# Moving one PSUM copy behind the Silu on ScalarE, and re-placing TensorE's filler matmuls

## The chip, the cores and the metric

The kernel runs on one core of one Trainium2 chip. The metric is the device time in microseconds; three runs of the kernel before gave a median of 1587.88 us (1585.14 to 1592.72). The engines are named as the profile does: PE (TensorE; PEld is its weight load), DVE (VectorE), ACT (ScalarE), POOL (GpSimd) and SP (SyncE, which issues all DMAs).

## The reference

The input is x of shape (4, 64, 64, 64): four images, 64 x 64 tokens of 64 channels. Three parts are computed one after the other.

```python
h = tok(x)                       # window attention: 8x8 windows, 8 heads of 8, 2D rotary, projection
h = h + mamba(layernorm(h))      # rms norm, in_proj, 4-tap causal conv, silu,
                                 # delta = softplus(x_branch @ projDelta_w.T + projDelta_b)
                                 # h_t = exp(delta*A) * h_{t-1} + (x_branch*delta) * B_t ; y_t = sum_n h_t * C_t
                                 # (y + x_branch*D) * silu(z) @ out_proj_w.T + residual
h = h + moe(layernorm(h))        # router (32 hidden, 6 experts, top 2), 3-layer experts of 64
```

The recurrence runs over the 4096 tokens of an image, with 128 channels times 16 states.

## The kernel before, in words

**Chunks.** The 16384 tokens are cut into 16 chunks of 1024 (`NCH`). The recurrence of a chunk is 32 scans of 128 partitions by 512 columns on DVE (`L1057`): 16 groups of 8 channels x 16 states, for two halves of the chunk. One scan is one **slot**, n = 0 to 31 (`SLOTS`), and the whole kernel is written in slots: every engine runs `body(c, odd)` for c = -3 to 17, loops over the 32 slots, and in each slot issues the small pieces of work that belong to it.

**Software pipeline.** While chunk c is in its recurrence, chunk c+3 (slots 8 to 31) and c+2 (slots 0 to 7) is in attention, chunk c+2 in the projection and first norm, chunk c+1 in the conv, Silu and softplus, and chunk c-1 (c-2 in the first slots) in the experts. Nothing schedules at run time: each engine executes its list in the order written, and waits on semaphores.

**The work of a slot.** ACT computes the decay, exp(delta*A), of the slot two later (`decay`, L792) into one of two PSUM banks; it waits for the scan that used the bank. DVE scans (`L1057`), and in every second slot multiplies the input by B (`feed`, L1047). POOL multiplies the state by C (`weigh`, L1279); PE sums over states every fourth slot (`collect`, L450).

**The places that the change touches.**

- *ACT, slot 9.* After the decay of slot 11, chunk c+1's Silu (L907, 128 x 2048) needs another table set: `tables("silu_and_others")` before it, `tables("natural_log_exp_and_others")` behind it (both L782 in the profile). Between the first load and the Silu stands `project(c+2, 9)`: the copy of the transposed attention output from PSUM into `attT` (L785; the profile calls the tile `sq`, whose memory it shares). Behind the second load stand the three small operations of the second norm of chunk c-1 (`inv_root`, L841, L842, L845), then slot 10's decay.
- *PE, slots 9 to 12.* Slot 9: the transposes (L522) that the copy reads. Slot 11: key and query products (L470), then `project_on` (L529), which waits for the copy, then the first softplus product (L616, `d0`), which waits for the Silu. Slot 12: transposes of the second norm's output (L642), which wait for POOL (`fsq`, L1269) and for DVE's reading of L529; then `d1` (L616).
- *DVE, slot 11.* `hid` (L1108) reads the projection, and stands ahead of the scan of slot 12.
- *PE, fillers.* `keep_busy` (L440) issues bf16 matmuls of zeros into the y bank, adding nothing to it, `FILLERS[n]` of them at the start of slot n. They wait for nothing and nothing waits for them; each is one 128 x 512 matmul.
- *PE and DVE, slots 23 to 29.* `weights` (L685, PE) fills a single bank with one expert's weight, and DVE multiplies by it (L1146), six times in turn; the third layer (L726) follows.

Of the kernel before, what the change touches and what calls it, by code (L numbers as in the profile page):

```python
# [84 lines left out]
      "T": [19, 20, 22, 23, 25, 26, 28, 29], "P": [21, 21, 24, 24, 27, 27, 30, 30]}  # L85


FILLERS = {16: 3, 17: 2, 23: 4, 24: 4, 25: 2}


SOFT = (15, 16, 17, 18, 19, 20, 21, 22)
# [30 lines left out]
def tower(nc, x, packed, select, out):  # L122
    with ExitStack() as ctx:
# [112 lines left out]
        def col(name, a=0, b=None):  # L236
            lo, hi = COL[name]
            lo2, hi2 = lo + a, hi if b is None else lo + b
            if lo >= N_KEPT:
                return once[:, lo2 - N_KEPT:hi2 - N_KEPT]  # L240
            return wts[:, lo2:hi2]
# [46 lines left out]
        def past(k):  # L288

            return k >= 0  # L290
# [5 lines left out]
        def has(k):  # L296

            return 0 <= k < NCH

        def ahead(c, n, k):  # L300

            at = (c, n + k) if n + k < SLOTS else (c + 1, n + k - SLOTS)
            return at if has(at[0]) else None

        def attention_at(c, n):


            return (c + 3, n - 8) if n >= 8 else (c + 2, n + 24)
# [117 lines left out]
        def _(pe):  # L426
# [10 lines left out]
            def keep_busy(n):  # L437

                for _ in range(FILLERS.get(n, 0)):
                    pe.matmul(y_ps[:, :], zeros[:, :], top_sel[:, 0:8, :], start=False, stop=True, skip_group_check=True)  # L440
# [339 lines left out]
        def _(act):  # L780
            def tables(name):
                act.preload_act_table_set(name)  # L782

            def copy(out_, in_):
                return act.activation(out_, in_, ACT.Copy)  # L785

            def decay(k, n):
                g = group(n)
                act.wait_ge(dl_in[n % 4].sem, dl_in[n % 4].at(k, 16 * (n // 4) + 16))
                if n > 1 or past(k - 1):  # L790
                    act.wait_ge(scanned.sem, scanned.at(k, n - 1))
                act.activation(decay_ps[n % 2][:, :], dl[:, n % 4, :], ACT.Exp, scale=a_neg[:, g:g + 1])\  # L792
                   .then_inc(decayed.sem, 1)

            def values_out(k, s):
                if s == 18:
                    use = A["top"]
                    act.wait_ge(use.filled, use.full(k))
                    for hp in range(4):
                        last = act.activation(top_row[0:64, hp, :], use.bank[0:64, 0:128], ACT.Copy, scale=top_mask[0:64, hp:hp + 1])  # L800
                    last.then_inc(use.drained, 1)
                for w in range(NW):
                    if s == AT["P"][w] + 1:
                        use = A[f"P{w}"]
                        act.wait_ge(use.filled, use.full(k))
                        if w == 0 and past(k - 1):
                            act.wait_ge(att_ready.sem, att_ready.at(k - 1, 1))
                        copy(pv[:, w, :, :], use.bank[:, 0:72].rearrange("p (h c) -> p h c", h=HEADS)).then_inc(use.drained, 1)
                for w in range(NW):
                    if s == AT["T"][w] + 1:  # L810
                        use = A[f"T{w}"]
                        act.wait_ge(use.filled, use.full(k))
                        act.activation(probsT[:, w % 2, :], use.bank[:, :], ACT.Exp, scale=SCALE).then_inc(use.drained, 1)  # L813
# [17 lines left out]
            def project(k, n):  # L831
                if n == 9:
                    use = O["oT"]
                    act.wait_ge(use.filled, use.full(k))
                    if past(k - 1):
                        act.wait_ge(O["proj"].filled, O["proj"].full(k - 1))
                    copy(attT[:, :], use.bank[:, :]).then_inc(use.drained, 1)
# [65 lines left out]

            def soften(k, q, n):
                if n == 9:
                    act.wait_ge(Bk["z1"].drained, Bk["z1"].empty(k))
                    act.activation(xz[:, q, :, :], xz[:, q, :, :], ACT.Silu).then_inc(silu_ready.sem, 1)  # L907
                    tables("natural_log_exp_and_others")
                if n == 13:
                    act.wait_ge(Bk["d1"].drained, Bk["d1"].empty(k))  # L910
                    act.activation(ex_d[:, :], ex_d[:, :], ACT.Exp, scale=-1.0).then_inc(soft_act.sem, 1)
                    act.wait_ge(soft_act.sem, soft_act.at(k, 1))
                    act.activation(ln_d[:, :], ex_d[:, :], ACT.Ln, bias=1.0).then_inc(soft_act.sem, 1)

            def second(k, q, n):
                if n == 1:
                    rep(k, "c1", 1)
                if n in (4, 20):
                    skip(k, q, n // 20)
# [40 lines left out]
            def route(k, n):  # L960
                if n == 16:
                    act.wait_ge(route_pool.sem, route_pool.at(k, 1))
                    act.activation(rt[:, 2, :, :], rt[:, 1, :, :], ACT.Exp).then_inc(route_act.sem, 1)
                    act.activation(rt[:, 3, :, :], rt[:, 1, :, :], ACT.Relu, scale=1e34, bias=1.0).then_inc(route_act.sem, 1)
                if n == 19:
                    act.wait_ge(route_pool.sem, route_pool.at(k, 5))
                    act.activation(rt[:, 13, :, :], rt[:, 8, :, :], ACT.Relu, scale=1e38, bias=1.0).then_inc(route_act.sem, 1)
                    act.wait_ge(route_pool.sem, route_pool.at(k, 7))
                    act.activation(st_f[:, 14, :], st_f[:, 13, :], ACT.Exp).then_inc(route_act.sem, 1)

            def layers(k, n):
                name = LAYERS_ACT.get(n)
                if name:
                    what, e = name.split("_")
                    e = int(e)
                    for s, use in enumerate((F[name], G[name])):
                        act.wait_ge(use.filled, use.full(k))
                        if what == "h1":
                            act.activation(e1[:, s, :], use.bank[:, :], ACT.Relu, bias=col("eb1", e, e + 1))\  # L979
                               .then_inc(use.drained, 1)  # L980
                        else:
                            bias = eb2_x[:, e:e + 1] if s else col("eb2", e, e + 1)
                            act.activation(ew[:, EP * s + e, :], use.bank[:, :], ACT.Relu, bias=bias).then_inc(use.drained, 1)  # L983

            def heads(k, s):

                if 6 <= s < 10:
                    for h in (2 * s - 12, 2 * s - 11):
                        if h == 0:
                            act.wait_ge(roped.sem, roped.at(k, 1))  # L990
                        act.activation(k_heads[:, :, h, :], rot[:, 1, :].rearrange("p (w j) -> p w j", w=NW), ACT.Copy,  # L991
                                       scale=col("headmask", h, h + 1)).then_inc(heads_act.sem, 1)

            def body(c, odd):
                for n in range(SLOTS):
                    k, s = attention_at(c, n)
                    if has(c - 1):
                        layers(c - 1, n)
                        route(c - 1, n)
                    far = ahead(c, n, 2)  # L1000
                    if far:
                        decay(*far)
                    if has(k):
                        values_out(k, s)
                    if has(c + 1) and n == 9:
                        tables("silu_and_others")
                    if has(c + 2):
                        project(c + 2, n)
                    if has(c + 1):
                        soften(c + 1, 1 - odd, n)  # L1010
                    if has(c):
                        second(c, odd, n)
                    if has(c - 1):
                        experts(c - 1, n)
                    if has(c - 2):
                        experts(c - 2, SLOTS + n)
                    if has(k):
                        attend(k, s)
                        heads(k, s)
                    if has(c + 1):  # L1020
                        prepare(c + 1, 1 - odd, n)
                    if has(c + 2):
                        normalize(c + 2, n)
# [9 lines left out]
            act.wait_ge(setup_dve, 13)  # L1033
            copy(top_sel[:, :, :], top_few[:, :].unsqueeze(2).to_broadcast([128, 2 * NW, 64])).then_inc(setup_act, 1)
            rounds(body)

        @block.vector
# [495 lines left out]
```

## Time and profile before

| | before |
|---|---|
| median of 3 runs | 1587.88 us (1585.14 to 1592.72) |
| the profiled execution | 1587.88 us |
| its span | 1586.1 us |
| mean granted TensorE clock | 0.884 |
| PE busy | 1170.9 us (74%) |
| DVE busy | 1234.6 us (78%) |
| ACT busy | 1032.6 us (65%) |
| POOL busy | 1108.7 us (70%) |

No engine is busy throughout: DVE is the busiest, with 78% of the span. The granted clock is 1.00 (2.4 GHz) or 0.50 (1.2 GHz) in every stretch; 0.884 is the mean of the two over the span. The profile's chain of waits covers only the end of the program, so the steady chunks are read from the timeline and from busy times of chosen stretches.

### The profile page before, as it was taken

The page shows a single profiled execution, that of the slowest core. Times are in us where ns is not written, and L with a number is a line of the kernel's source. Part 1 is how long each engine was busy: PE and PEld are TensorE (multiplying, and loading weights), DVE is VectorE, ACT ScalarE, POOL GpSimd, SP SyncE. Part 2 cuts the span into 40 slices and gives each one's busy share as a digit, 9 for nine tenths or more (in the row PEclk, how much of TensorE's full clock was granted, in tenths as well). Part 3 has the DMA queues.
Part 4 walks back from the last instruction along what each step waited for, and adds up shares of the span by engine and source line. Part 5 has one row for each costly group of instructions (what it writes and reads, how often), then busy time and mean ns, then how long its engine had stood idle before and what let it go on. Part 6 is the DMA issues. An engine that isn't in the chain of part 4 may idle for free. (4 is left out here: it accounts for less than half of the span.)

```text
span 1586.1 us, 25729 instructions
## 1 busy us (share of the span) xinstructions
PE 1170.9 (74%) x7941; PEld 554.2 (35%) x8036; DVE 1234.6 (78%) x1341; ACT 1032.6 (65%) x1973; POOL 1108.7 (70%) x1540
## 2 busy tenths in 40 slices
PE   3765868787868787887869687878878696666655
PEld 1441525252525334252525252342525252212121
DVE  1112798898989798988988897979988888879841
ACT  2245767778685868677776868686867857473521
POOL 2014597878777787868787788868786877877630
PEclk9967979899999899999999999998999997878765
DMA  2002797797868778777878787877877786979810
GB/s 73 2 14 71 201 259 205 209 246 193 244 186 250 185 230 218 216 204 211 230 201 231 182 251 193 246 194 215 224 212 212 194 228 199 247 202 261 225 39 7
DMA packets 205984, 301.64 MB, mean 190 GB/s; under 512 B 70220, under 2 KB 70424, under 8 KB 205720
## 3 DMA queue, kind: packets, MB, share of 16 engines
q1 hardware_dynamic: 205848, 299.99, 68.9%
q8 instruction: 65, 1.06, 0.3%
q14 instruction: 71, 0.58, 0.2%
HBM read 274.75 MB, written 20.97 MB: 186 GB/s over the span
## 5 line engine op out<-in xcount | busy, mean ns | idle before, releaser
L1279 POOL TENSOR_TENSOR hc<-hs,c_rep 128x512 f32<-128x512 f32 x512 | 656.2, 1286 | 195.4 <-DVE hs L1057 195.4
L1057 DVE TENSOR_TENSOR_SCAN hs<-bank,state,xd 128x512 f32<-128x512 f32 x512 | 645.4, 1272 | 68.8 <-issue 56.2
L792 ACT ACTIVATE bank<-dl,a_neg 128x512 f32<-128x512 f32 x512 | 350.2, 686 | 211.4 <-DVE hs L1057 209.8
L1047 DVE TENSOR_TENSOR xd<-xd,bank 128x1024 f32<-128x1024 f32 x256 | 305.7, 1194 | 13.2 <-PE bank L435 6.7
L450 PE MATMUL bank<-hc,wts 128*32 128x512 f32 x1024 | 165.1, 703 | 4.4 <-POOL hc L1279 3.1
L560 PE MATMUL both<-q_diag,k_heads 128*128 128x128 f32 x1024 | 151.5, 297 | 15.2 <-issue 8.5
L560 PEld LDWEIGHTS both<-q_diag,k_heads 128*128 128x128 f32 x1024 | 152.2, 213 | 10.6 <-issue 5.0
L1078 DVE TENSOR_REDUCE neg_max<-both 128x16 f32<-128x1024 f32 x64 | 77.1, 1204 | 74.7 <-PE both L548 74.7
L548 PE MATMUL both<-k_heads,q_diag 64*64 64x512 f32 x512 | 83.1, 722 | 52.5 <-ACT k_heads L991 27.0
L717 PE MATMUL bank<-e,wts 64*64 64x512 f32 x384 | 69.2, 796 | 66.0 <-ACT e L979 66.0
L685 PE MATMUL bank<-wT,w_sel 128*128 128x512 f32 x96 | 52.8, 550 | 63.0 <-DVE ew L1146 61.9
L813 ACT ACTIVATE probsT<-both 128x512 f32<-128x512 f32 x128 | 75.3, 588 | 34.5 <-PE both L560 34.2
L979 ACT ACTIVATE e<-bank,wts 128x512 f32<-128x512 f32 x96 | 60.8, 684 | 39.9 <-PE bank L706 39.6
L573 PEld LDWEIGHTS both<-v_diag,probsT 128*64 128x64 f32 x2048 | 68.1, 138 | 50.5 <-issue 37.1
L706 PE MATMUL bank<-fT,wts 64*128 64x512 f32 x192 | 65.4, 760 | 26.0 <-ACT ew L983 24.4
L573 PE MATMUL both<-v_diag,probsT 128*64 128x18 f32 x2048 | 75.9, 213 | 11.6 <-ACT probsT L813 11.5
L991 ACT ACTIVATE k_heads<-rot,wts 128x512 f32<-128x512 f32 x128 | 84.0, 712 | 0.4
L616 PE MATMUL bank<-xz,wts 128*128 128x512 f32 x128 | 72.4, 650 | 9.7 <-ACT xz L907 5.5
L1146 DVE TENSOR_TENSOR ew<-ew,bank 128x512 f32<-128x512 f32 x96 | 64.2, 669 | 17.4 <-PE bank L685 17.4
L440 PE MATMUL bank<-top_sel,zeros 128*128 128x512 bf16 x208 | 67.0, 428 | 4.2 <-issue 3.5
L470 PE MATMUL both<-xT,wts 64*64 64x512 f32 x256 | 37.5, 655 | 36.7 <-ACT xT L785 19.0
L1299 POOL TENSOR_TENSOR att<-pv,rec 128x512 f32<-128x512 f32 x16 | 17.2, 1078 | 66.9 <-DVE rec L1099 66.9
(170 smaller groups left out, 2097.8 us busy)
## 6 DMA issues: line engine op xcount, KB each, us to landing
xd<-xdel_rows SPq DMA_DIRECT2D x512, 256.0 KB, 4.7
dl<-delta_rows SPq DMA_DIRECT2D x512, 256.0 KB, 4.4
delta_rows<-delta SPq DMA_DIRECT2D x16, 512.0 KB, 3.3
xdel_rows<-xdel SPq DMA_DIRECT2D x16, 512.0 KB, 3.2
xin<-in_x_dram SPq DMA_DIRECT2D x32, 128.0 KB, 3.3
q_diag<-rot SPq DMA_DIRECT2D x64, 64.0 KB, 3.9
out_dram<-res SPq DMA_DIRECT2D x256, 16.0 KB
wts<-in_packed_dram SPq DMA_DIRECT2D x1, 1528.5 KB, 6.7
```

What stands on the lines that cost most here:

```text
L450: last = pe.matmul(y_ps[32 * g:32 * g + 32, :], col("y_sel", 32 * i, 32 * i + 32), hc[:, n % 8, :], start=False, stop=True, skip_group_che ...
L548: last = pe.matmul(use.bank[to:to + 64, :], q_diag[p, w + odd, to:to + 64], k_heads[p, w + odd, :, :], start=True, stop=True)
L560: last = pe.matmul(use.bank[:, 128 * hp:128 * hp + 128], k_heads[:, w, 2 * hp:2 * hp + 2, :], q_diag[:, w, :], start=False, stop=True, ski ...
L573: last = pe.matmul(use.bank[64 * par:64 * par + 64, 18 * hp:18 * hp + 18], probsT[:, w % 2, 128 * hp + 64 * (par ^ w % 2):128 * hp + 64 * ...
L616: pe.matmul(use.bank[:, :], col(wt), xz[:, q, h, :], start=True, stop=True).then_inc(use.filled, 1)
L792: act.activation(decay_ps[n % 2][:, :], dl[:, n % 4, :], ACT.Exp, scale=a_neg[:, g:g + 1])\
L813: act.activation(probsT[:, w % 2, :], use.bank[:, :], ACT.Exp, scale=SCALE).then_inc(use.drained, 1)
L991: act.activation(k_heads[:, :, h, :], rot[:, 1, :].rearrange("p (w j) -> p w j", w=NW), ACT.Copy, scale=col("headmask", h, h + 1)).then_in ...
L1047: dve.tensor_tensor(pair, pair, b_ps[:, :].unsqueeze(1).to_broadcast([128, 2, BAND]), ALU.mult)\
L1057: dve.tensor_tensor_scan(hs[:, n % 4, :], decay_ps[n % 2][:, :], xd[:, n % 8, :], state[:, g:g + 1], ALU.mult, ALU.add).then_inc(scanned.s ...
L1078: dve.tensor_reduce(neg_max[:, w:w + 2, :], both[:, :, :].rearrange("p b (h j) -> p b h j", h=HEADS), X_AXIS, ALU.max, negate=True).then_i ...
L1279: pool.tensor_tensor(hc[:, n % 8, :], hs[:, n % 4, :], c_rep[:, BAND * h:BAND * h + BAND], ALU.mult)\
```

## The change

Two calls move on ACT, and the table of fillers on PE changes.

```diff
-FILLERS = {16: 3, 17: 2, 23: 4, 24: 4, 25: 2}
+FILLERS = {13: 3, 14: 3, 16: 3, 17: 2}
 ...
             def soften(k, q, n):
                 if n == 9:
+                    tables("silu_and_others")
                     act.wait_ge(Bk["z1"].drained, Bk["z1"].empty(k))
                     act.activation(xz[:, q, :, :], xz[:, q, :, :], ACT.Silu).then_inc(silu_ready.sem, 1)
                     tables("natural_log_exp_and_others")
 ...
                     if has(k):
                         values_out(k, s)
-                    if has(c + 1) and n == 9:
-                        tables("silu_and_others")
-                    if has(c + 2):
-                        project(c + 2, n)
                     if has(c + 1):
                         soften(c + 1, 1 - odd, n)
                     if has(c):
                         second(c, odd, n)
 ...
                     if has(k):
                         attend(k, s)
                         heads(k, s)
+                    if has(c + 2):
+                        project(c + 2, n)
                     if has(c + 1):
                         prepare(c + 1, 1 - odd, n)
```

On ACT, from the first table load of slot 9 to the decays of slots 10 and 11; `sq<-bank` is the moved copy, `xz<-xz` the Silu. Before:

```order
L782 ACT_TABLE_LOAD
L785 ACTIVATE sq<-bank 128x512
L907 ACTIVATE xz<-xz 128x2048
L782 ACT_TABLE_LOAD
L841 ACTIVATE st_f<-st_f,eps 128x8
L842 ACTIVATE st_f<-st_f,eps 128x8
L845 ACTIVATE st_f<-st_f 128x8
L792 ACTIVATE bank<-dl,a_neg 128x512 x2
```

The same stretch after the change:

```order
L782 ACT_TABLE_LOAD
L908 ACTIVATE xz<-xz 128x2048
L782 ACT_TABLE_LOAD
L841 ACTIVATE st_f<-st_f,eps 128x8
L842 ACTIVATE st_f<-st_f,eps 128x8
L845 ACTIVATE st_f<-st_f 128x8
L785 ACTIVATE sq<-bank 128x512
L792 ACTIVATE bank<-dl,a_neg 128x512 x2
```

The copy went from ahead of the Silu to behind the second load and the three small operations, still ahead of slot 10's decay.

On PE, slots 12 to 17 after the change, from the `d1` product on (`xz,wts`); before, the same rows stood there without the first two `L440` rows:

```order
L616 MATMUL bank<-xz,wts 128x512
L440 MATMUL bank<-top_sel,zeros 128x512 x3
L435 MATMUL bank<-xz,wts 128x512
L450 MATMUL bank<-hc,wts 32x512 x4
L647 MATMUL bank<-fT,wts 64x512
L502 MATMUL both<-wts,xT 64x64 x8
L440 MATMUL bank<-top_sel,zeros 128x512 x3
L652 MATMUL bank<-rw_2,ew 128x12 x4
L502 MATMUL both<-wts,xT 64x64 x8
```

Three fillers now stand behind `d1` and three ahead of the router's second product (L652).

On PE, slots 22 to 25 before, with the experts' weights (`wT,w_sel`) and the scores (`k_heads,q_diag`):

```order
L616 MATMUL bank<-xz,wts 128x512
L440 MATMUL bank<-top_sel,zeros 128x512 x4
L685 MATMUL bank<-wT,w_sel 128x512
L440 MATMUL bank<-top_sel,zeros 128x512 x4
L548 MATMUL both<-k_heads,q_diag 64x512 x4
L685 MATMUL bank<-wT,w_sel 128x512
L440 MATMUL bank<-top_sel,zeros 128x512 x2
L450 MATMUL bank<-hc,wts 32x512 x4
```

After the change the three `L440` rows are gone and the five others stand in the same order. The order on DVE, POOL and SP is the same in both kernels.

## Rows read from the trace of the kernel before

**Rows 1.** Busy time, three stretches: bounds, us, engines' busy (instructions), granted clock, DMA share, GB/s.

```profile
349.77:435.03 85.26, 66.59 (x500) 31.77 (x502) 76.84 (x83) 63.93 (x124) 68.78 (x96) 0.96 0.82 220
...
609.10:697.56 88.46, 69.73 (x500) 33.94 (x502) 76.88 (x83) 63.95 (x124) 69.03 (x96) 0.92 0.77 217
697.56:783.18 85.62, 67.74 (x500) 32.71 (x502) 76.83 (x83) 64.05 (x124) 68.56 (x95) 0.94 0.79 213
```

**Rows 2.** All instructions of line L1099, one per chunk.

```profile
L1099 DVE RECIPROCAL rec<-pv x16: 552/554/555, 68.5 to 1308.5; 128x64 f32<-128x64 f32 x16
```

**Rows 3.** Busy time of shorter stretches, columns as in rows 1.

```profile
663.70:667.10 3.40, 3.13 (x15) 1.71 (x17) 3.40 (x5) 1.16 (x3) 3.09 (x7) 1.00 0.85 255
684.20:691.00 6.80, 6.58 (x31) 4.84 (x31) 5.80 (x7) 4.23 (x11) 3.52 (x6) 0.50 0.88 222
752.50:755.90 3.40, 3.40 (x13) 2.57 (x15) 3.40 (x4) 1.17 (x2) 3.14 (x7) 0.50 0.98 234
769.40:776.20 6.80, 6.26 (x76) 5.58 (x79) 6.77 (x8) 5.92 (x15) 4.09 (x5) 1.00 0.99 247
721.80:728.60 6.80, 6.05 (x22) 1.18 (x22) 4.39 (x8) 5.79 (x12) 5.78 (x8) 0.50 0.60 164
```

**Rows 4.** Timeline of PE, slots 4 and 5: start us, us, what [idle before].

```profile
597.63 0.65 PE L573 MATMUL both<-v_diag,probsT 128*64 128x18 f32 x16 [0.49 <-ACT probsT L813]
682.84 0.65 PE L573 MATMUL both<-v_diag,probsT 128*64 128x18 f32 x16 [0.82 <-ACT probsT L813]
```

**Rows 5.** Timeline of ACT, slots 9 to 12.

```profile
700.87 1.28 ACT L782 ACT_TABLE_LOAD   x1
702.63 0.60 ACT L785 ACTIVATE sq<-bank 128x512 f32<-128x512 f32 x1 [0.48 <-PE bank L522]
703.13 1.90 ACT L907 ACTIVATE xz<-xz 128x2048 f32<-128x2048 f32 x1
...
706.34 0.30 ACT L841 ACTIVATE st_f<-st_f,eps 128x8 f32<-128x8 f32 x1
...
706.84 1.28 ACT L792 ACTIVATE bank<-dl,a_neg 128x512 f32<-128x512 f32 x2
708.06 0.67 ACT L899 ACTIVATE delta<-bank,wts 128x512 f32<-128x512 f32 x1
...
710.85 0.69 ACT L899 ACTIVATE delta<-bank,wts 128x512 f32<-128x512 f32 x1 [0.26 <-PE bank L616]
```

**Rows 6.** Timeline of PE, slots 11 to 14.

```profile
704.73 1.16 PE L529 MATMUL bank<-wts,sq 128*128 128x128 f32 x8
...
709.33 0.63 PE L642 MATMUL bank<-wts,fsq 128*128 128x128 f32 x4 [2.58 <-POOL fsq L1269]
709.79 1.02 PE L616 MATMUL bank<-xz,wts 128*128 128x512 f32 x2
...
715.39 1.06 PE L652 MATMUL bank<-rw,ew 64*128 64x12 f32 x8 [1.25 <-ACT ew L950]
```

**Rows 7.** Timeline of DVE, slots 11 to 15.

```profile
706.15 0.68 DVE L1108 TENSOR_TENSOR hid<-bank,h_bias 128x512 f32<-128x512 f32 x1
707.60 1.28 DVE L1057 TENSOR_TENSOR_SCAN hs<-bank,state,xd 128x512 f32<-128x512 f32 x1 [0.76 <-issue]
...
712.79 1.28 DVE L1057 TENSOR_TENSOR_SCAN hs<-bank,state,xd 128x512 f32<-128x512 f32 x1 [0.43 <-issue]
```

**Rows 8.** Timeline of PE, slots 23 and 24.

```profile
653.54 1.04 PE L440 MATMUL bank<-top_sel,zeros 128*128 128x512 bf16 x4
654.61 1.09 PE L548 MATMUL both<-k_heads,q_diag 64*64 64x512 f32 x8
658.01 0.49 PE L685 MATMUL bank<-wT,w_sel 128*128 128x512 f32 x1 [2.31 <-DVE ew L1146]
```

**Rows 9.** Timeline of PE: one group of matmuls at either clock.

```profile
689.33 1.89 PE L450 MATMUL bank<-hc,wts 128*32 128x512 f32 x8
...
711.60 1.06 PE L450 MATMUL bank<-hc,wts 128*32 128x512 f32 x8
```

## The prediction, made before the changed kernel ran

> **What bounds the kernel now.** I read first the page's busy shares and its row of granted clock. DVE is busy for 78% of the span, so no engine is the bound throughout, and the clock changes between its two levels all the time. So I took the steady part chunk by chunk: the time from one chunk's L1099 to the next, with the clock [rows 1]. Slot 8, where L1099 stands, is a fixed mark. The chunks alternate. One takes 88.46 us, the next 85.62 us, with the same DVE and ACT work to within 0.1 us. An earlier one took 85.26 us. Ten chunks lie between the L1099 at 435.03 [rows 1] and the last, at 1308.5 [rows 2]: 873.5 us, or 87.35 each. Against the undisturbed 85.26 that is 2.1 us a chunk, 21 us in all. The first thing to explain is that difference.
>
> Second, short stretches with their clock [rows 3]. In the long chunk PE runs at 1.2 GHz from 684.20 to 691.00 (slots 5 to 7), busy for 6.58 of 6.80 us, and DVE is busy for only 5.80. In the same slots of the next chunk (769.40 to 776.20) the clock is full, PE executes 76 matmuls instead of 31, and DVE is busy for 6.77. This one stretch separates the long chunk from the short one. What PE did before it fell: it waited 0.82 us for ACT's probsT, where in the short chunk it waited 0.49 [rows 4]. So tenths of a microsecond of PE idle time decide about some three.
>
> Third, what goes ahead of either kind. Before the quiet slots 5 to 7 at 769, the clock was low at slots 27 and 28 (752.50 to 755.90), and PE was busy in all of its 3.40 us. Before the disturbed slots at 684 it was full there (663.70 to 667.10), and PE was idle for a part [rows 3]. A PE that comes late out of a low stretch has its work packed closer in slots 3 and 4, and the clock holds there. One late in its queue costs little: the short chunk with that stretch takes 85.62 against 85.26 without.
>
> All chunks also share a low stretch at slots 17 to 19 (721.80 to 728.60) [rows 3]. The fillers of slots 16 and 17, on either side of it, stay as they are.
>
> Fourth, the timelines around slot 11. The scan of slot 12 starts at 707.60 after 0.76 us of idle time [rows 7]. It wants slot 10's decay on ACT, which starts at 706.84 [rows 5].
>
> **The copy moves.** On ACT the load ends at 700.87 + 1.28 = 702.15. The copy then waits 0.48 us for PE's transposes and runs until the Silu starts at 703.13 [rows 5]. After the change the Silu starts at 702.15, ends at 704.05, the second load (1.28 like the first) ends at 705.35, and the three small operations take 706.84 - 706.34 = 0.50, to 705.85. The copy runs to 706.45, and the decay starts at about 706.35. The wait of 0.48 us has gone, and nothing else has become shorter.
>
> The reader of the copy is worse off. L529 started at 704.73 [rows 6]. It now starts at about 706.6, is done at 707.75, and `hid`, which ran at 706.15, runs at 707.75. Queued behind `hid` on DVE is the scan of slot 12. It starts 0.6 us after `hid`, at 708.35 instead of 707.60: 0.75 us later. Queued behind L529 on PE is `d0`, which ends at about 708.6, and ACT's reading of it moves from 708.06 to 708.65, by 0.6 us.
>
> How much of this lasts? POOL gets the norm's factors 1.0 us earlier. So L642, which waited 2.58 us for POOL, is released not by POOL at 708.35 but by `hid`, at about 708.5, and `d1` ends at 709.95 instead of 710.81 [rows 6]. ACT no longer waits the 0.26 us for it at 710.85 [rows 5], and the small idle times around take up another 0.1 to 0.2. The scan of slot 15, which waited 0.43 us at 712.79 [rows 7], absorbs most of DVE's delay. What reaches slot 16 is about 0.6 - 0.26 - 0.2 = 0.15 us. The bounds are -0.48 (all of the removed wait kept) and +0.75 (all of DVE's delay kept). I take +0.15, since both late chains meet idle time that the rows show. In 14 chunks that would be 2 us by itself; the ends are -7 and +10 us.
>
> **The six new fillers.** Four fillers take 1.04 us [rows 8], so three take 0.8. In slot 14 they stand ahead of L652, which waits 1.25 us for ACT [rows 6]. In slot 13 they stand between `d1` (done at 709.95) and a product that wants DVE's feed after scan 12, at 708.35 + 1.2 + 1.2 = 710.75. Both places hide them. Cost: nothing. If that cover were gone it would be 1.6 us a chunk, up to 26 us in 16 chunks.
>
> **The ten removed fillers.** At slots 23 to 25 nothing waits for them. After the four of slot 24 PE runs L548 (1.09 us) and is idle for 2.31 us until DVE has multiplied [rows 8]. Without fillers PE has 1.09 us of work between about 653.7 and 658.0. I expect the clock to fall there in every chunk: that leaves PE idle for far longer than the 0.82 us at which it fell in rows 4. The price is bounded from below by nothing: DVE's feed, maxima and multiplications keep it busy there, and PE has 2.31 us to give. Above it is bounded by what slots 5 to 7 cost, 88.46 - 85.62 = 2.84 us. The nearest row is the low stretch at slots 27 and 28, whose chunk is 85.62 - 85.26 = 0.36 us longer. I take 0.1 us, because half of that stretch already has the idle time to catch up in. Under a low clock the same group takes 1.89 us instead of 1.06 [rows 9]; a chain of four such groups fits into the idle time of those slots.
>
> The gain is indirect. After a low stretch at slots 24 to 27 PE comes late into the next chunk, as the short chunks do now, and the small delays of the first part act the same way. So the stretch at slots 5 to 7 should not come in most chunks.
>
> **The sum.** Nine of the ten chunks at 85.26 + 0.15 = 85.4, and one, in the settling, at 88.5: 857.1 us instead of 873.5, so -16.4. The span goes from 1586.1 to about 1569.7. The profiled execution took 1.8 us more than its span and is itself the median of the three runs, 1587.88, so the time is about 1571 us.
>
> **Rivals.** (B) The alternation stays. For it: the fall hangs on 0.33 us of PE idle time [rows 4], and +0.15 us may not be enough; the low stretch at 24 to 27 may be caught up with before slot 3. Then the time is 1587.9 + 14 x 0.15 = 1590 us.
>
> (C) Slower. Where L529 ran at 704.73, PE now waits until 706.6 for the copy. If the clock falls there, `d0`, L642 and `d1` (1.0, 0.6, 1.0 us) run at 1.2 GHz and, by the ratio of rows 9, take 0.8 + 0.5 + 0.8 = 2.1 us more, on the chain from the Silu to the scan of slot 15. In 14 chunks that is 29 us: 1601 us beside the gain above, 1617 without it. It decides from 1.2 us a chunk on. Against it: PE's new wait is 1.8 us long, while the 2.58 us wait behind it goes, and the new fillers stand right behind `d1`.
>
> A sentence on C from the notes: the Trainium skill ("TensorE: Matmul & The Clock Gate", Part 4: PE-mode transpose) holds that transposes don't count as PE activity for the clock as other matmuls do. L522 and L642, on both sides of the new wait, are transposes, so by it C is likelier than the busy times alone say; rows 6 cannot settle it, as the clock was full there.
>
> (D) The phase shifts so far that the stretch at slots 17 to 19 goes as well in some chunks. PE's groups there would save 0.8 us each by rows 9, three in a row 2.5 us. In half of the chunks that is 18 us more: 1553 us. Against it: the layers' products there wait for ACT, whose order is unchanged.
>
> **The numbers.** The forecast has 0.45 (its own range 1560 to 1580), D 0.1, B 0.23, C 0.22. What a measurement of this kernel can tell from no change is about 0.5%, 8 us; D and the forecast are faster, C slower: 0.55, 0.23, 0.22. The range is 1553 to 1603: it leaves out C without the gain, and what is below D.
>
> **What would show it.** Right: L1099 to L1099 about 85.4 us nearly throughout; full clock at slots 5 to 7; a low stretch at slots 24 to 27 in every chunk; the Silu 1.28 us after the start of its table load, where 2.26 us lie between them now; `hid` 1.6 us later against the chunk's mark; scan 12 0.7 us later, scan 16 0.1 to 0.2. Wrong: long chunks as before (B); granted clock 0.50 around slots 12 to 14, with `d0` or `d1` taking 1.9 us (C); an idle DVE at slots 25 to 28 in front of L1146, which would price the missing fillers higher than I did.

## The result, and the profile after

The changed kernel takes 1611.45 us (median of 4 runs, 1610.56 to 1614.32); the kernel before took 1588.43 us beside it. The ratio is 1.016 (95% interval 1.0138 to 1.0181): slower, where faster was forecast. Against the sum of the prediction, 1571, that is 40 us. The profiled execution took 1613.73 us with a span of 1611.9.

The page of the changed kernel first, its span and its busy times:

```profile
span 1611.9 us, 25696 instructions
PE 1214.2 (75%) x7972; PEld 558.6 (35%) x7972; DVE 1240.2 (77%) x1341; ACT 1033.2 (64%) x1973; POOL 1107.6 (69%) x1540
```

DVE, ACT and POOL have the same work as before to within 6 us, while PE is busy 43 us longer with four fillers less in each chunk (six new, ten gone). PE's work has become slower, not more: the mean granted clock fell from 0.884 to 0.851.

Two steady chunks from one L1098 (L1099 before) to the next, and then short stretches; the columns are those of [rows 1]:

```profile
529.34:617.99 88.65, 71.94 (x502) 33.58 (x498) 77.32 (x84) 63.99 (x124) 68.78 (x96) 0.88 0.74 208
617.99:706.83 88.84, 72.01 (x502) 33.58 (x498) 77.73 (x83) 63.97 (x124) 68.73 (x96) 0.88 0.75 211
...
604.50:611.30 6.80, 5.98 (x75) 4.95 (x73) 6.77 (x8) 5.87 (x15) 4.09 (x5) 1.00 0.87 233
626.90:630.30 3.40, 3.37 (x10) 2.39 (x11) 1.25 (x2) 1.17 (x2) 1.63 (x4) 0.50 0.38 125
667.90:678.10 10.20, 9.18 (x23) 3.00 (x24) 8.90 (x11) 3.71 (x10) 8.46 (x15) 0.50 0.87 251
```

The alternation of [rows 1] has gone, and from 441 us on every chunk but one (85.92 us) is now long. The third row is slots 4 to 7: full clock, DVE busy all the time, as in the short chunks of [rows 3]. That part of the forecast came. The fourth row is slots 11 and 12: 1.2 GHz, with DVE busy for only 1.25 of 3.40 us. The fifth begins in slot 24 and lasts 10.2 us. In the clock's row the first kind of stretch (slots 5 to 7) is missing in chunks 2 to 7, 11 and 12, the second (from slot 11 on) is there in all of chunks 3 to 9, 11 and 12, and the third in all of them.

Around slot 11 of the fourth row, PE and then DVE:

```profile
626.93 2.08 PE L529 MATMUL bank<-wts,sq 128*128 128x128 f32 x8 [1.71 <-ACT sq L785]
628.80 1.78 PE L616 MATMUL bank<-xz,wts 128*128 128x512 f32 x2
```

```profile
629.05 0.69 DVE L1107 TENSOR_TENSOR hid<-bank,h_bias 128x512 f32<-128x512 f32 x1 [2.39 <-PE bank L529]
```

L529 waits 1.71 us for the moved copy and then takes 2.08 us, where it took 1.16 before [rows 6], and `hid` waits 2.39 us for it.

Whom DVE waited for (engine and line, released by: total us, times, longest), before and after. Before:

```profile
DVE ew L1146 <- PE bank L685: 17.4, 11, 7.8
DVE hid L1108 <- PE bank L529: 0.5, 1, 0.5
```

After:

```profile
DVE ew L1145 <- PE bank L685: 37.6, 34, 7.8
DVE hid L1107 <- PE bank L529: 33.4, 15, 5.1
```

Two waits of DVE grew by 20 and 33 us: the one for the experts' weights at slots 26 and 27, and the one for the projection at slot 11. To see how much of a wait remains as time, I took the length of each slot, from the start of its scan to the start of the next, as a mean over chunks 2 to 12. Slot 11 grew by 1.4 us, slots 14 and 15 by 0.4, slots 26 and 27 by 1.4, while slots 5 and 7 shrank by 0.95 and slot 19 by 0.4. With small differences elsewhere that is 1.7 us a chunk.

### The profile page after: what moved, and what is told of

Its sections match the earlier page's. It is cut to its first block, busy times and chain, and to the rows that moved or that the text cites. A ratio compares the mean times of both kernels' runs of the same rounds, so it can differ in the third digit from the quotient of the medians.

```text
span 1611.9 us, 25696 instructions
## 1 busy us (share of the span) xinstructions
PE 1214.2 (75%) x7972; PEld 558.6 (35%) x7972; DVE 1240.2 (77%) x1341; ACT 1033.2 (64%) x1973; POOL 1107.6 (69%) x1540
## 4 chain that ended last, share of the span: by engine, by line
PE 35%; ACT 16%; DVE 13%; issue 10%; POOL 10%; DVEq 0%; POOLq 0%; ACTq 0%
DVE hs L1056 7%; POOL hc L1278 6%; PE bank L450 5%; PE bank L717 3%; ACT bank L792 3%; PE bank L616 2%; DVE xd L1046 2%; ACT L782 2%; ACT e L980 2%; PE bank L706 2%; PE both L560 2%; ACT k_heads L992 2%; PE bank L630 2%; PE bank L440 2%; PE bank L685 2%
## 5 line engine op out<-in xcount | busy, mean ns | idle before, releaser
L450 PE MATMUL bank<-hc,wts 128*32 128x512 f32 x1024 | 166.8, 711 | 3.2 <-POOL hc L1278 2.0
L685 PE MATMUL bank<-wT,w_sel 128*128 128x512 f32 x96 | 63.1, 657 | 55.3 <-DVE ew L1145 43.2
L616 PE MATMUL bank<-xz,wts 128*128 128x512 f32 x128 | 81.9, 728 | 18.6 <-ACT ex_d L900 13.8
L1145 DVE TENSOR_TENSOR ew<-ew,bank 128x512 f32<-128x512 f32 x96 | 65.1, 678 | 37.6 <-PE bank L685 37.6
L706 PE MATMUL bank<-fT,wts 64*128 64x512 f32 x192 | 61.5, 719 | 26.2 <-ACT ew L984 25.0
L685 PEld LDWEIGHTS bank<-wT,w_sel 128*128 128x128 f32 x96 | 23.6, 246 | 138.6 <-issue 72.7
L726 PE MATMUL bank<-ew,wts 128*64 128x512 f32 x96 | 70.7, 828 | 0.9 <-DVE ew L1145 0.9
L726 PE MATMUL bank<-ew,ew_x 128*64 128x512 f32 x96 | 70.7, 828 | 0.0
```

Of the source, the lines that this page charges most:

```text
L450: last = pe.matmul(y_ps[32 * g:32 * g + 32, :], col("y_sel", 32 * i, 32 * i + 32), hc[:, n % 8, :], start=False, stop=True, skip_group_che ...
L616: pe.matmul(use.bank[:, :], col(wt), xz[:, q, h, :], start=True, stop=True).then_inc(use.filled, 1)
L685: pe.matmul(use.bank[:, :], w_sel[:, j, :], wT[:, :], start=True, stop=True)\
L726: last = pe.matmul(use.bank[64 * s:64 * s + 64, :], w3, ew[:, EP * s + e, :], start=False, stop=True, skip_group_check=True)
```

## Experiments

Fifteen kernels ran. The kernel before was timed beside each set, with medians from 1587.6 to 1589.9 us. "Moves" is the change on ACT.

| run | ACT | fillers (slot: number) | other | us | ratio (95%) |
|---|---|---|---|---|---|
| changed | moves | 13: 3, 14: 3, 16: 3, 17: 2 | | 1611.5 | 1.016 (1.014 to 1.018) |
| e1 | moves | as before | | 1580.6 | 0.996 (0.994 to 0.999) |
| e2 | before | as changed | | 1605.8 | 1.012 (1.009 to 1.016) |
| e3 | moves | changed + 23: 4, 24: 4, 25: 2 | | 1581.9 | 0.994 (0.991 to 0.997) |
| e4 | before | before, 16: 14 | | 1576.9 | 0.993 (0.990 to 0.996) |
| e5 | moves | changed + 24: 4 | | 1574.4 | 0.992 (0.989 to 0.994) |
| e6 | moves | as changed | 7 ahead of L529 | 1595.3 | 1.004 (1.002 to 1.006) |
| e7 | moves | before, 16: 14 | | 1593.4 | 1.003 (1.001 to 1.005) |
| e8 | before | as before | 3 ahead of slot 3's transposes | 1566.6 | 0.987 (0.983 to 0.992) |
| e9 | moves | as before | as e8 | 1574.4 | 0.992 (0.989 to 0.995) |
| e10 | before | before, 16: 14 | as e8 | 1570.4 | 0.990 (0.986 to 0.993) |
| e11 | before | 16: 3, 17: 2, 24: 4 | | 1569.1 | 0.989 (0.985 to 0.993) |
| e12 | before | 16: 3, 17: 2 | | 1592.0 | 1.003 (1.001 to 1.005) |
| e13 | moves | 16: 3, 17: 2 | | 1610.4 | 1.013 (1.010 to 1.016) |
| e14 | before | 16: 3, 17: 2, 24: 4 | as e8 | 1563.5 | 0.985 (0.981 to 0.989) |
| e15 | moves | 16: 3, 17: 2, 24: 4 | | 1576.6 | 0.992 (0.989 to 0.995) |

### The change in its two parts: e1, e2, e3

e1 is the changed kernel with the old table:

```diff
-FILLERS = {13: 3, 14: 3, 16: 3, 17: 2}
+FILLERS = {16: 3, 17: 2, 23: 4, 24: 4, 25: 2}
```

> Only the two calls on ACT are moved; the fillers stay at slots 16, 17, 23, 24 and 25. Theory M (the late copy is the cost: PE waits for it, the clock falls at slot 11, and hid and d0 come late): slot 11 takes 5.5 us or more instead of 4.15 in most chunks, slots 26 and 27 are as before (3.0 and 1.8 us), and the time is about 1605 to 1612 us. Theory F (the missing late fillers are the cost): the slots 26 and 27 are as before and the time is 1588 us within 4.

Measured: 1580.6 us, faster than before, so theory M falls; theory F has the slots right, but the time is 3 us below its range. In the profile `hid` waits for the late projection, as the prediction said, with the clock full:

```profile
789.62 1.16 PE L529 MATMUL bank<-wts,sq 128*128 128x128 f32 x8 [1.71 <-ACT sq L785]
790.62 1.02 PE L616 MATMUL bank<-xz,wts 128*128 128x512 f32 x2
```

```profile
790.82 0.69 DVE L1107 TENSOR_TENSOR hid<-bank,h_bias 128x512 f32<-128x512 f32 x1 [1.47 <-PE bank L529]
791.43 1.27 DVE L1056 TENSOR_TENSOR_SCAN hs<-bank,state,xd 128x512 f32<-128x512 f32 x1
```

Slot 11 is 0.74 us longer than in the kernel before and slot 14 0.45 shorter, so 0.3 us remains. The chunks by L1098 to L1098 show what that does (the last long one, the short one behind it, and a later one):

```profile
521.44:610.33 88.89, 70.65 (x500) 34.66 (x502) 76.78 (x83) 63.94 (x124) 68.76 (x95) 0.90 0.77 211
610.33:695.45 85.12, 67.67 (x500) 31.78 (x502) 77.00 (x83) 63.92 (x124) 68.56 (x95) 0.94 0.77 214
...
865.96:951.27 85.31, 67.50 (x500) 31.86 (x502) 76.99 (x83) 63.94 (x124) 68.76 (x96) 0.94 0.81 222
```

From 610 us on there is no long chunk: eight in a row take between 85.12 and 85.34 us. So with the old table the moves are enough to keep slots 5 to 7 quiet there.

e2 is the reverse, the new table with ACT's old order:

```diff
-FILLERS = {16: 3, 17: 2, 23: 4, 24: 4, 25: 2}
+FILLERS = {13: 3, 14: 3, 16: 3, 17: 2}
```

> Only the table of fillers is changed; ACT's order is the one before. Theory F: a stretch of 1.2 GHz at slots 24 to 27 in every chunk, slots 26 and 27 together 1.3 us longer, slot 11 as before (4.15 us), and the time 1605 to 1612 us. Theory M: PE catches up, 1588 us within 4. If both are partly right, both kernels lie near 1600.

Measured: 1605.8 us, so theory F holds in the main. Slots 26 and 27 are 1.4 us longer than before, and slots 14 and 15 too, by 1.4 us, which neither theory had. Slots 5 to 7 are quiet in ten of the twelve chunks 1 to 12, so the table alone brings that too.

e3 has the moves and all fillers, old and new.

> The changed kernel with the fillers of slots 23 to 25 put back, so fillers at 13, 14, 16, 17, 23, 24 and 25. Theory M: about as slow as the changed kernel, 1605 to 1612 us. Theory F: 1588 us or, if slots 5 to 7 stay quiet, down to 1575. Additive: some 17 us (13 chunks by 1.3) below the changed kernel, 1594.

Measured: 1581.9 us, but its runs lie between 1564.7 and 1601.1, the widest spread of all. The time lies where theory F has it, and it says that the late fillers are worth about 30 us with the moves and the six others present. The execution in its profile is the longest of the ten, and there the low stretch at slots 5 to 7 stays in nine of twelve chunks. So the moves do not make these slots quiet every time.

### Which of the ten: e5 and e11

e5 puts four of the ten back into the changed kernel:

```diff
-FILLERS = {13: 3, 14: 3, 16: 3, 17: 2}
+FILLERS = {13: 3, 14: 3, 16: 3, 17: 2, 24: 4}
```

> The changed kernel with four of the ten removed fillers put back, those at the start of slot 24, which stand in PE's longest idle time there. Theory F1 (what counts is whether PE goes idle long enough for the clock to fall): the low stretch at slots 24 to 28 goes or starts later, slots 26 and 27 fall from 4.8 + 1.4 us towards the 4.8 of before in sum, 16 us less than the changed kernel or more, 1580 to 1597 us. Theory F2 (all ten are needed): still low at slots 24 to 28, 1605 to 1612 us.

Measured: 1574.4 us, below the range of theory F1. Four matmuls of zeros in each chunk are worth 37 us. Slots 26 and 27 lose all of their 1.4 us, as F1 has it. What it did not have is that the low stretch at slot 11 goes as well: slot 11 is 0.67 us longer than before instead of 1.38. The chunk, from L1098 to L1098, and the two halves of slots 23 to 28:

```profile
693.00:778.36 85.36, 70.06 (x506) 32.87 (x502) 77.21 (x84) 64.07 (x124) 68.78 (x96) 0.92 0.80 219
...
651.80:658.60 6.80, 4.45 (x24) 1.32 (x24) 6.80 (x8) 2.70 (x5) 6.72 (x8) 1.00 0.86 260
658.60:665.40 6.80, 6.80 (x19) 3.13 (x17) 6.80 (x9) 2.85 (x10) 5.09 (x11) 0.50 0.94 277
```

The clock still falls in every chunk, from the second on for 6.8 us. But it falls at slot 25 and not at slot 24, and DVE does not lose a tenth of a microsecond: it is busy for 6.80 of 6.80. The timelines of PE tell the two apart. In e5, from the four fillers on:

```profile
652.09 1.04 PE L440 MATMUL bank<-top_sel,zeros 128*128 128x512 bf16 x4
653.17 1.09 PE L548 MATMUL both<-k_heads,q_diag 64*64 64x512 f32 x8
656.57 0.49 PE L685 MATMUL bank<-wT,w_sel 128*128 128x512 f32 x1 [2.31 <-DVE ew L1145]
656.99 1.07 PE L450 MATMUL bank<-hc,wts 128*32 128x512 f32 x8
657.99 1.51 PE L666 MATMUL bank<-wT,eb 24*128 24x512 f32 x2
659.47 0.79 PE L685 MATMUL bank<-wT,w_sel 128*128 128x512 f32 x1
```

In the changed kernel, the same work without them:

```profile
665.52 1.09 PE L548 MATMUL both<-k_heads,q_diag 64*64 64x512 f32 x8 [0.92 <-DVE neg_max L1077]
668.92 0.79 PE L685 MATMUL bank<-wT,w_sel 128*128 128x512 f32 x1 [2.31 <-DVE ew L1145]
669.65 1.94 PE L450 MATMUL bank<-hc,wts 128*32 128x512 f32 x8
671.51 2.07 PE L666 MATMUL bank<-wT,eb 24*128 24x512 f32 x2
673.51 0.80 PE L685 MATMUL bank<-wT,w_sel 128*128 128x512 f32 x1
```

And DVE there:

```profile
674.42 0.69 DVE L1145 TENSOR_TENSOR ew<-ew,bank 128x512 f32<-128x512 f32 x1 [0.34 <-PE bank L685]
675.02 1.28 DVE L1056 TENSOR_TENSOR_SCAN hs<-bank,state,xd 128x512 f32<-128x512 f32 x1
677.26 0.69 DVE L1145 TENSOR_TENSOR ew<-ew,bank 128x512 f32<-128x512 f32 x1 [0.96 <-PE bank L685]
```

From the first L685 to the next PE takes 2.90 us in e5 and 4.59 in the changed kernel. The difference is the first L685, L450 and part of L666 at half the clock. Without a wait, a DVE multiplication (L1145) comes 2.9 us after the one ahead of it. The one that needs the second L685 is late by 0.34 us, and the next by 0.96: 1.3 of the 1.4 us of slots 26 and 27. The 2.31 us that PE is idle here stand ahead of the first L685 in both kernels, and the slow groups behind it can't use them.

e11 is the kernel before with the same four only, six fillers less than it has:

```diff
-FILLERS = {16: 3, 17: 2, 23: 4, 24: 4, 25: 2}
+FILLERS = {16: 3, 17: 2, 24: 4}
```

> The kernel before with only four of its ten late fillers, those of slot 24 (and 3 in slot 16, 2 in 17). Theory F1: as in the changed kernel with these four, the low stretch begins at slot 25, costs slots 26 and 27 nothing and leaves slots 5 to 7 quiet: 1567 to 1575 us, faster than the kernel before. Theory F2: it is as good as the kernel before only, 1588 us.

Measured: 1569.1 us, with twelve chunks in a row of 85.28 to 85.34 us. Theory F1 holds, and here is what the forecast described: a low stretch at slots 25 to 28 in every chunk, and none at slots 5 to 7.

### The six new ones: e12, e13, e15

e12 is the kernel before with fillers at slots 16 and 17 only.

```diff
-FILLERS = {16: 3, 17: 2, 23: 4, 24: 4, 25: 2}
+FILLERS = {16: 3, 17: 2}
```

> The kernel before without any of its ten late fillers, and without the six new ones: fillers at slots 16 and 17 only. Against the table alone (1606 us) it tells what the six fillers of slots 13 and 14 do. If they do nothing: 1606 us within 4. If they hold the clock at slots 12 to 15, up to 1612 us and above; if they only take PE's time there, 1600 us or below.

Measured: 1592.0 us, 14 us below e2. With ACT's old order the six fillers cost something, which the prediction's price of nothing did not have. Whether that holds with the moves:

> The changed kernel without its six new fillers of slots 13 and 14. In ACT's order of before these six cost 14 us once the late ones were gone (1605.8 against 1592.0). Theory S (they cost by themselves, some 0.5 to 1 us a chunk at slots 14 and 15): 1597 to 1604 us here. Theory N (the prediction's price of nothing holds with the moves, since the moved copy relieves slots 14 and 15): 1608 to 1614 us.

e13 (the table of e12, ACT's order of the changed kernel): 1610.4 us beside 1611.5 with the six. And with the clock held at slot 24:

> ACT's moves, with the fillers of slots 16 and 17 and four at slot 24, without the six. Against the changed kernel with four at slot 24 (1574.4 us) it tells what the six cost where nothing else is disturbed: nothing (1572 to 1577) by theory N, 5 us or more less by theory S. Against the same fillers in the order of before (1569.1 us) it tells what the moves alone cost: 0.2 to 0.3 us a chunk, some 4 us, or nothing if the chunk of 85.3 us takes it up.

e15: 1576.6 us beside 1574.4 with the six. So in the order of the change the six cost nothing, as predicted, twice. In the old order they cost 14 us where the late ones are missing. How they do that is not settled: e2's slots 14 and 15 are 0.7 us longer than e12's, slot 19 is 0.6 us longer, and slots 5 and 7 are 0.5 us shorter, but e2 and e12 also differ in which chunks have low stretches at slots 12 to 15.

### Slot 11: e6

e6 adds seven fillers to the changed kernel, in the place where PE waits for the moved copy:

```diff
                     use = O["proj"]
+                    for _ in range(7 if has(k - 2) else 0):
+                        pe.matmul(y_ps[:, :], zeros[:, :], top_sel[:, 0:8, :], start=False, stop=True, skip_group_check=True)
                     fill(use, k)
```

> The changed kernel with seven fillers on PE directly ahead of the product that waits for the moved copy (L529), in PE's idle 1.7 us. Theory: of the 1.4 us that slot 11 takes more, 0.7 is the copy's lateness and stays, and the rest is the low clock and goes; slot 11 at 4.9 us, about 0.7 + 0.4 us a chunk less, 1597 us, if the low stretch at slots 24 to 28 stays. Rival (the fall at slot 11 only follows from the delay that the low stretch at slots 24 to 28 makes, and the saving there is given back elsewhere): slot 11 at 4.9 us, but the time 1608 to 1612 us.

Measured: 1595.3 us, 16 below the changed kernel. Slot 11 is 0.76 us longer than before instead of 1.38, just what the full clock leaves in e1; slots 26 and 27 stay 1.5 us longer. In e6's timeline the seven fillers stand where the wait was, and L529 (L531 here) has its full speed again:

```profile
622.07 1.69 PE L528 MATMUL bank<-top_sel,zeros 128*128 128x512 bf16 x7
623.85 1.16 PE L531 MATMUL bank<-wts,sq 128*128 128x128 f32 x8
```

Slots 14 and 15 are 0.9 us shorter than in the changed kernel and slot 19 is 0.6 us shorter, which together is more than the 0.6 us that slot 11 gives. The theory holds: in the changed kernel the clock at slot 11 is a cost of its own. By the medians the account with e5 closes: of the 37 us that the four fillers at slot 24 are worth, 16 are won here, and the 21 left are 14 chunks by the 1.5 us of slots 26 and 27.

It is not the moves alone that make the clock fall there. L529's wait is 1.7 us in most chunks of e1 and e5 too. Low stretches that begin at slots 11 to 13 are found, in chunks 1 to 12, as follows. The changed kernel, e2, e12 and e13, which have no late fillers, have ten or eleven of them. e6, with none either but seven at slot 11, has no such stretch. The kernels with late fillers and 3 in slot 16 have none or one. With 14 in slot 16 (e4, e7, e10) there are six in each, although the late fillers are there too. At slot 11 itself they begin only in kernels with the moves.

### What the tenths at slot 3 are worth: e8, and e9, e14

e8 tests the first reading of the prediction by itself, with ACT and the table as before:

```diff
                         use = Bk[f"n{i2}"]
                         fill(use, k)
+                        for _ in range(3 if i2 == 0 else 0):
+                            pe.matmul(use.bank[:, :], zeros[:, :], top_sel[:, 0:8, :], start=True, stop=True)
```

> The kernel before with three fillers in slot 3, ahead of the transposes of the first norm, written to the bank that these use next. They fill part of the 0.5 to 0.8 us in which PE waits for probsT. Theory A (those tenths decide the fall of the clock at slots 5 to 7, and that is what makes every second chunk long): full clock at slots 5 to 7 in all steady chunks, 85.3 to 85.6 us each, 1570 us within 4. Rival (PE is late by as much and the fall only moves): the alternation stays, 1588 us or above.

Measured: 1566.6 us, ratio 0.987. Where PE waited for probsT by [rows 4], e8's timeline of PE has:

```profile
671.28 0.81 PE L584 MATMUL bank<-top_sel,zeros 128*128 128x512 bf16 x3
671.92 0.60 PE L587 MATMUL bank<-wts,sq 128*64 128x128 f32 x4
672.45 0.65 PE L573 MATMUL both<-v_diag,probsT 128*64 128x18 f32 x16
673.28 0.65 PE L573 MATMUL both<-v_diag,probsT 128*64 128x18 f32 x16 [0.18 <-ACT probsT L815]
```

The three fillers turned most of the idle time into work, and the chunks (two in a row):

```profile
599.55:684.74 85.19, 68.02 (x509) 32.08 (x505) 76.74 (x83) 63.94 (x124) 68.78 (x96) 0.96 0.81 221
684.74:770.25 85.51, 68.84 (x509) 32.88 (x505) 76.83 (x84) 64.06 (x124) 68.75 (x96) 0.94 0.80 220
```

No steady chunk is long. Theory A holds: filling those tenths takes 23 us off the kernel before by the medians (1589.9 beside it). In four chunks of e8 the low stretch at slots 27 and 28 is still there; it was not needed for the quiet.

e9 adds the moves to e8.

> Both moves of ACT, the fillers of before, and the three fillers in slot 3 of the run e8. The moves alone reached chunks of 85.3 us from the seventh chunk on; with slot 3 held they should have them from the second on, so the two gains are one and the same: 1566 to 1572 us. If the moves bring something of their own, below 1563.

Measured: 1574.4 us, a little above the expected range and 8 above e8, so the moves bring nothing beyond the quiet slots 5 to 7. e11 and e15 say the same: 1569.1 without the moves, 1576.6 with them. Both pairs point to a cost of the moves, of 5 to 8 us, but their ratios' intervals overlap, so it is not shown.

e14 is e8 with the table of e11.

> The kernel before with fillers at 16, 17 and four at 24 only, and the three of slot 3 ahead of the norm's transposes. Both parts reach the same chunk of 85.3 us by themselves, so together they should save only the first long chunk as well: 1564 to 1569 us. If the low stretch at slots 25 to 28 and the fillers of slot 3 add up: below 1560.

Measured: 1563.5 us, ratio 0.985 (0.981 to 0.989). It is the lowest median of all, below both kernels; the interval of e8 overlaps with it. As expected the two parts do not add up, since both end in the same chunk of 85.3 us.

### The stretch at slots 17 to 19: e4, e7, e10

e4 fills PE's idle time in slot 16:

```diff
-FILLERS = {16: 3, 17: 2, 23: 4, 24: 4, 25: 2}
+FILLERS = {16: 14, 17: 2, 23: 4, 24: 4, 25: 2}
```

> The kernel before with 14 fillers in slot 16 instead of 3: they fill PE's idle 3.7 us there, in which the clock falls in every chunk. Theory C (the clock, not the waiting, is what slots 17 to 19 cost): full clock at slots 17 to 19, slot 19 at 3 us instead of 5.3, and 20 to 40 us less, 1550 to 1568 us. Rival (the stretch is bound by ACT's order, and fillers only delay PE): no change within 4 us, or 0.5 us a chunk slower.

Measured: 1576.9 us, between the ranges of the two theories. The stretch at slots 17 to 19 is gone (in four chunks one of slots 16 and 17 stands in its place), and slot 19 is 1.2 us shorter, but low stretches appear at slots 13 to 15 and 24 to 26 that were not there. e7 (moves, 14 in slot 16) and e10 (e8, 14 in slot 16):

> Both moves of ACT with the fillers of before, but 14 in slot 16. If the two gains add up (7 us for the moves alone, 11 us for the 14 fillers): 1570 us. If the later copy and the earlier layers disturb each other (low clock at slots 11 to 15 in most chunks): 1577 to 1585 us.

> The kernel before with the three fillers in slot 3 and 14 in slot 16. If slots 5 to 7 and 17 to 19 both keep the full clock: chunks of about 83 to 84.5 us, 1545 to 1560 us. If the stretches of low clock only move to slots 11 to 15 and 24 to 28, as they did in part with 14 fillers alone: 1566 us or above.

Measured: 1593.4 and 1570.4 us. e7 is slower than either theory had it, and e10 is as its second one says. Neither gain adds to the other: the stretch at slots 17 to 19 is gone or shrunk to slots 16 and 17 in both, and low stretches at slots 11 to 15 and 24 to 28 are there in its place. That the fillers shift the work, and so bring these, fits but is not shown step by step.

## Why the prediction was wrong, step by step

**What bounds the kernel: right.** The alternation and its cause, tenths of PE idle time ahead of slot 5, were read from [rows 1, 3, 4], and e8 shows it: three fillers there and every steady chunk is short, 23 us less, where the prediction set out from a difference of 21.

**The copy moves: right by themselves.** Predicted: `hid` 1.6 us later against the chunk's mark, slot 12's scan 0.75 us later, most of it taken up by slot 15. Measured with the moves alone: `hid` 1.5 us later, slot 11 longer by 0.74 us, slot 14 shorter by 0.45, 0.3 us left where 0.15 was taken. In the changed kernel `hid` is 2.5 us later, as the clock falls there.

**The six new fillers: right in this kernel** (e13, e15), though not in the old order of ACT (e12 against e2).

**The ten removed fillers: this step failed.** It priced them at 0.1 us a chunk, after the nearest row of its kind, the stretch at slots 27 and 28 [rows 3]; they cost 1.4 us a chunk at slots 26 and 27. Its bound, 2.84, held, even for the 37 us that four of them are worth, 2.6 us a chunk. That the clock would fall at slots 24 to 27 in every chunk was right. What was wrong is that PE could take up the slower work: "PE has 2.31 us to give", and that a chain of four groups at half clock "fits into the idle time of those slots". The 2.31 us lie ahead of the first L685. The groups that become slow, L450 and L666, lie behind it, between two L685 for which DVE has only 2.9 us. In e5, where the clock falls at slot 25, they fit; in the changed kernel, where it falls at slot 24, they don't. The nearest row did not show this. In the stretch at slots 27 and 28 of the kernel before, other groups stand between the L685:

```profile
752.41 0.77 PE L685 MATMUL bank<-wT,w_sel 128*128 128x512 f32 x1 [1.27 <-DVE ew L1146]
752.99 0.65 PE L558 MATMUL both<-top_row,top_sel 128*128 128x512 bf16 x1
753.43 1.92 PE L560 MATMUL both<-q_diag,k_heads 128*128 128x128 f32 x8
755.00 0.77 PE L685 MATMUL bank<-wT,w_sel 128*128 128x512 f32 x1
```

From one L685 to the next PE takes 2.59 us there, at half clock, and DVE is busy for all of the 3.40 us [rows 3].

**Rival C came too**, in part. The clock does fall at slot 11 in the changed kernel, and holding it there gives 16 us back (e6), half of the rival's 29. The prediction gave this rival 0.22 and no term in the sum. The fall hangs on the late fillers too: with four of them or all ten kept, the same ACT order and the same wait of 1.7 us leave the clock full in nearly all chunks (e1, e5, e15), if slot 16 has no more than its three. Why the missing late fillers bring it about half a chunk away was not measured step by step; that the work of every chunk arrives there at another time is an argument and not shown. The rule on transposes of the Trainium skill ("TensorE: Matmul & The Clock Gate", Part 4: PE-mode transpose), cited for this rival, does not decide it: the same transposes stand on both sides of the same wait in e1, where the clock stays full, and in the changed kernel, where it falls.

**The indirect gain: it came, but is less sure than forecast, and too small for the cost.** Slots 5 to 7 are quiet in chunks 2 to 7, 11 and 12, which gives 0.95 us a chunk. e5, the changed kernel with four matmuls of zeros more in each chunk, has 85.3 us a chunk and takes 1574.4 us, near the 1571 that were forecast. But a low stretch at slots 24 to 27 does not by itself make slots 5 to 7 quiet: e6 and e12 have it in every chunk, and in five of the twelve chunks 1 to 12 the clock still falls between slots 4 and 6.

The sum with measured terms, by mean slot lengths of chunks 2 to 12: the late fillers 1.4, slot 11 1.4, slots 14 and 15 0.4, slots 5 and 7 -0.95, slot 19 -0.4, others -0.15: 1.7 us a chunk. By 14 chunks this is 24 us, and 23.0 were measured. The time lies outside the range, near the one for rival C without the gain, 1617; but the gain did come, and the late fillers cost what C had not counted.

## What to carry to other kernels

Fillers in PE's idle time can hold the clock for the work behind them. Before taking such matmuls out, look at which of that work has a partner that waits, and price it at both clocks; idle time that lies ahead of it does not help. When the same chunk takes two different times in turn with the same work, compare what PE did ahead of the point at which they part; here it was a few tenths of a microsecond of idle time, and three fillers there were a cheap experiment. Test fillers and reordering apart: here the moves alone gave 7 us and the table alone cost 18.

## What the runs showed that was not expected

Kernels with quite different fillers settle in the same chunk time: 85.3 us in e1, e5, e11 and e14 (in e11 85.31 to 85.34 in eleven chunks of twelve), although e1's work has 0.3 us of delay in slots 11 to 14 that e11's has not. In e13 the ten middle chunks take 88.5 to 89.2 us, most of them 88.7, and the changed kernel has 88.4 to 89.3 in most. In e5, e11 and e13 the low stretches begin in nearly the same slots in each of these chunks, so the place of the low clock and the chunk's time repeat together. A sum of tenths does not tell which of the two times a kernel settles in, and why it is these two is left open here.

A low stretch need not cost time: e14, the kernel with the lowest median, has a mean granted clock of 0.868, and the kernel before has 0.884. The mean does not tell what the clock costs; where it is low has to be looked at.
